# Copies out of PSUM moved from VectorE to ScalarE in the fp4 feed-forward stage of a hybrid block

**Profiler page.** The page is one execution under the profiler, slowest core; times in us unless marked ns, Lnnn a source line. Parts: engine busy times, 40 slices in busy tenths (PEclk is TensorE's granted clock), DMA queues, the critical chain, the costliest instruction groups (busy, mean ns, idle before and its releaser), DMA issues.

```text
span 6370.8 us, 48089 instructions; the slowest of 8 cores (6343.7 to 6370.8 us)
## 1 busy us (share of the span) xinstructions
PE 2735.9 (43%) x14344; PEld 1353.2 (21%) x14344; DVE 3957.6 (62%) x4225; ACT 1098.4 (17%) x1327; POOL 203.1 (3%) x296
## 2 busy tenths in 40 slices
PE   0133333333333233435353467766776424434343
PEld 0022222222221111212121222222222212212121
DVE  0477877777776567483837455446455475665845
ACT  0222222122122000000000136601663000000000
POOL 0001111110110000000000000000000000000000
PEclk9955565555555667767676789978898767766776
DMA  7011111111111112122221000010001112121223
GB/s 127 19 38 40 40 40 40 40 40 34 39 38 32 50 55 75 55 81 65 81 65 53 28 7 1 1 40 14 1 1 47 53 48 89 56 71 45 75 65 121
DMA packets 278305, 303.93 MB, mean 48 GB/s; under 512 B 98202, under 2 KB 213658, under 8 KB 277794
## 3 DMA queue, kind: packets, MB, share of 16 engines
q1 hardware_dynamic: 258242, 236.33, 12.5%
q0 software_dynamic: 19808, 64.53, 4.3%
HBM read 266.15 MB, written 38.27 MB: 48 GB/s over the span
## 4 chain that ended last, share of the span: by engine, by line
DVE 51%; PE 25%; DMA 8%; issue 6%; ACT 6%; SPq 2%; DVEq 1%; another core or an unknown queue 0%; ACTq 0%; PEldq 0%; POOL 0%; POOLq 0%; PEld 0%
PE PS L1068 5%; PE PS L1072 5%; DVE bigB L1690 3%; DMA bigB<-wuT_scr 3%; ACT med L1667 3%; PE PS L322 2%; PE PS L1623 2%; DVE bigA L1172 2%; DVE bigA L1189 2%; DVE bigA L1176 2%; DVE bigA L1187 2%; DVE qcol L1122 2%; DVE bigB L816 2%; PE PS L1638 2%; DMA bigA<-wdT_scr 2%
## 5 line engine op out<-in xcount | busy, mean ns | idle before, releaser
L1667 ACT ACTIVATE med<-PS 128x1024 bf16<-128x1024 f32 x512 | 524.6, 1025 | 755.0 <-PE PS L1638 595.8
L1087 DVE TENSOR_TENSOR bigC<-PS,bigB 128x512 bf16<-128x512 f32 (+1 forms) x192 | 124.3, 647 | 760.4 <-ACT bigB L1080 757.7
L1080 ACT ACTIVATE bigB<-PS 128x512 bf16<-128x512 f32 (+1 forms) x192 | 107.9, 562 | 2169.6 <-PE PS L1072 2169.5
L322 PE MATMUL PS<-c_eye,bigA 128*128 128x128 bf16 (+1 forms) x1120 | 121.6, 282 | 802.2 <-DVE bigA L1203 340.9
L1638 PE MATMUL PS<-med 128*128 128x512 bf16 x1024 | 321.5, 406 | 182.3 <-ACT med L1667 115.6
L1068 PE MATMUL PS<-bigB,med 128*128 128x512 bf16 (+1 forms) x768 | 288.3, 387 | 203.5 <-DMA bigB<-wuT_scr 203.5
L1022 PE MATMUL PS<-bigA,bigB 128*128 128x512 bf16 x944 | 265.8, 412 | 116.4 <-DMA bigA<-wdT_scr 84.0
L322 PE MATMUL PS<-c_eye,bigB 128*128 128x128 bf16 (+1 forms) x608 | 59.5, 270 | 593.4 <-DVE bigB L1203 590.8
L1068 PE MATMUL PS<-med 128*128 128x512 bf16 x768 | 300.0, 391 | 17.8 <-DVE xres L557 15.7
L1072 PE MATMUL PS<-med 128*128 128x512 bf16 x768 | 299.1, 389 | 0.0
L1072 PE MATMUL PS<-bigB,med 128*128 128x512 bf16 (+1 forms) x768 | 287.0, 386 | 0.0
(11 more groups left out here) (209 smaller groups left out, 6268.8 us busy)
## 6 DMA issues: line engine op xcount, KB each, us to landing
bigA<-wdT_scr SPq DMA_DIRECT2D x236, 256.0 KB, 2.8
bigB<-wdT_scr SPq DMA_DIRECT2D x116, 256.0 KB, 2.9
med<-wgT_scr SPq DMA_DIRECT2D x24, 1024.0 KB, 10.3
med<-wuT_scr SPq DMA_DIRECT2D x24, 1024.0 KB, 11.7
bigB<-wgT_scr SPq DMA_DIRECT2D x16, 1024.0 KB, 5.5
bigB<-wuT_scr SPq DMA_DIRECT2D x16, 1024.0 KB, 8.1
bigC<-wg POOLq DMA_DIRECT2D x44, 256.0 KB, 3.0
bigC<-wu POOLq DMA_DIRECT2D x44, 256.0 KB, 3.1
```

Of the source, the lines that this page charges most:

```text
L322: self.t(lambda t, sap=sap, i=i: t.transpose(self.bankb(bank)[0:prow, i * 128:(i + 1) * 128], sap, self.CST["eye128"][:]), inc=(i == n - 1))
L1667: self.s(lambda s, sb=sb, ptb=ptb: s.activation(out=ptb, in_=self.PS[:, sb * 512:(sb + 2) * 512], func=AF.Exp, scale=0.125), inc=True)
```

**Starting point.**

| what | before |
|---|---|
| time, median of 2 runs | 6399.16 us (6373.74 and 6424.58) |
| the profiled execution, time | 6372.36 us |
| the profiled execution, span of the slowest core | 6370.8 us |
| spans of the 8 cores | 6343.7 to 6370.8 us |
| granted TensorE clock, mean of each core | 0.712 to 0.718 |
| VectorE busy | 3957.6 us (62%) |
| TensorE busy | 2735.9 us (43%) |
| ScalarE busy | 1098.4 us (17%) |
| chain that ended last | VectorE 51%, TensorE 25%, DMA 8%, issue 6%, ScalarE 6% |

**Reference program.**

```python
def fp4_quant_dequant(x):            # blocks of 16 along the last dim
    scale = jnp.maximum(jnp.max(jnp.abs(xb), axis=-1, keepdims=True) / 6.0, 1e-12)
    idx = jnp.searchsorted(_MID, jnp.abs(xb / scale))
    return (_GRID[idx] * jnp.sign(xb / scale) * scale).reshape(shape)

def fp4_linear(x, w):
    return jnp.einsum('bsk,nk->bsn', fp4_quant_dequant(x), fp4_quant_dequant(w))

def ffn(x, w_gate, w_up, w_down):    # H, I = 1024, 2816
    h = silu(fp4_linear(x, w_gate)) * fp4_linear(x, w_up)
    return fp4_linear(h, w_down)

x = x + attn_a(layernorm(x))         # gated delta rule
x = x + ffn(layernorm(x))
x = x + attn_b(layernorm(x))         # softmax attention
x = x + ffn(layernorm(x))
```

**Patch.** The copies of the transposed blocks in `emit_xq` and `hquant` are done by ScalarE in place of VectorE. The tokens and waits follow: the projections wait for ScalarE's copies, `down_pass` waits for VectorE and for ScalarE, and the second pass of `emit_xq`, which reuses the buffer of the quantised tiles, waits on VectorE for all TensorE work emitted so far.

```diff
@@ emit_xq
             for pi in range(2):
                 self.w8("vector", guard)
+                if pi == 1:
+                    self.w8("vector", self.em.tok("tensor"))
                 self.ln_apply(tiles[2 * pi], xn_t(0))
                 self.ln_apply(tiles[2 * pi + 1], xn_t(1))
                 self.quant_tile(xn_pair, xq_pair, 2048, src_f32=True)
...
                     self.transpose8([xq_t(half)[:, c * 128:(c + 1) * 128]
                                      for c in range(8)],
-                                    4 + (i % 2), dst3, "vector")
-            self._tok_xqT = self.em.tok("vector")
+                                    4 + (i % 2), dst3, "scalar")
+            self._tok_xqT = self.em.tok("scalar")
@@ hquant
                 self.transpose8(
                     [hq_t(p)[:, (lo + c) * 128:(lo + c + 1) * 128]
                      for c in range(cnt)],
-                    4 + (bi % 2), hqT_g(i)[:, lo * 128:(lo + cnt) * 128], "vector")
+                    4 + (bi % 2), hqT_g(i)[:, lo * 128:(lo + cnt) * 128], "scalar")
@@ down_pass
             self.w8("tensor", self.em.tok("vector"))
+            self.w8("tensor", self.em.tok("scalar"))
```

**Forecast.** VectorE was taken to set the pace. Three groups of 15.1 us and one of 13.5 us give 58.8 us per stage, 118 us for two: 6372 to about 6255 us; forecast 6260 us, range 6225 to 6320 us.

**After the run.** The kernel now needs 2.0% less time.

The kernel after the change took 6257.3 us (median of 11 runs, 6244.87 to 6323.28) against 6391.16 us before (median of 10 runs measured beside them, 6373.74 to 6450.06). The ratio is 0.9796, with a 95% interval of 0.9755 to 0.9836: the change saves about 2%, and the interval reaches to both sides of that mark.

The account below looks back on a forecast made before the run.

Parts of the forecast that it names:

- Three gaps of 3.8 us per group: Between quantisations of hidden tiles: three gaps of 3.8 us per group of four tiles leave VectorE's path, about 11 us.
- Copies and residual updates side by side in front of the second down pass: After the fourth quantisation: the down pass follows in an estimated 4.6 us in place of 7.2 us.
- 1.6 us more where the next group's inputs are transposed: At the next group's inputs: VectorE waits for transposes alone, no longer copying for 1.49 us, which gives back 1.6 us.
- Nothing at the start of the projections: At the gate and up projections: nothing counted, as copies get longer while the residual updates move beside them.
- The new wait of the second pass costs nothing: VectorE's added wait for TensorE in the second pass costs nothing, since TensorE's down pass had ended that wait anyway.
- Sum 118 us: Both feed-forward stages together: 58.8 us saved in each, 118 us in all, from 6372 us to about 6255 us.
- The bound of 2%: Whole kernel: 6271 us is two per cent below before; chance 0.54 faster by over 2%, 0.43 within, 0.03 slower.
- The way to the other side: Before every down pass and projection: copies end last, 128 copies taking 0.32 us more add 41 us, 6413 us.

**Why the prediction was right.**

The main cause: VectorE, whose quantisations fill nearly all of the time between the gate and up projections and the second down pass, stopped after each hidden tile for TensorE's transposes and for its own three copies, and no longer does. The gap between two quantisations fell from 3.81 to 0.10 us, and the stretch from the end of the projections to the second down pass from 163.80 to 150.05 us, in each of eight groups: 110 of the 123 us that the two feed-forward stages became shorter. Of one such gap of 3.8 us before the change (core 1) 1.94 us were the copies themselves and 1.76 us VectorE's stand for the transposes and between the copies. That less work on VectorE is not enough, and that it must not wait for the copies, was shown on the chip: with all copies on ScalarE but VectorE waiting for them, VectorE's busy time was as low as after the change (3872.5 against 3872.4 us; before 3957.6 us), and the kernel's mean span was 6400 us, above the 6357 us of before. What VectorE would gain by keeping the copies and doing them later, behind the next quantisation, was not tried.

- **Three gaps of 3.8 us per group, 11 us.** Right: 3 x (3.81 - 0.10) = 11.1 us. With the copies of the hidden tiles alone on ScalarE the gap was 0.12 us, and the lowest time fell from 6374 to 6270 us.
- **Copies and residual updates side by side in front of the second down pass, estimated at 4.6 us in place of 7.2 us.** Right: 4.77 us, from 7.31 us. The trace shows TensorE there waiting for ScalarE's last copy and no longer for the residual updates. Together with the three gaps, 13.5 us were forecast and 13.75 us measured.
- **1.6 us more where the next group's inputs are transposed.** Somewhat too much: from the second down pass to the next input quantisation 4.07 us became 2.97 us, 1.1 us. The term took both copies (1.49 us and a handover) as standing behind the transposes. VectorE's first copy had begun 0.28 us before TensorE ended the second block, so this part was never on the path, and a handover of about 0.2 us from TensorE to VectorE stays.
- **Nothing at the start of the projections.** Somewhat too little: from the end of the input quantisation to the projections 4.73 us became 4.01 us, 0.72 us. The residual updates that moved beside the copies were worth more there than the longer copies cost. In six handovers these two misses, -3 and +4.3 us, nearly cancel. With the inputs' copies alone on ScalarE the two handovers gave 11.0 us, too little for the times to show (ratio 0.9977, interval 0.9936 to 1.0017).
- **The new wait of the second pass costs nothing.** Against before this holds: VectorE stood for TensorE at this place before as well, 2.77 us in the mean of the 48 handovers on all cores (the 5.27 us of the prediction is the longest of them), and the next quantisation now comes 1.1 us sooner behind the down pass. But VectorE stands longer here than before, 4.20 us in the mean: its first normalisation of the inputs now begins 1.7 us ahead of the down pass (5535.98 against 5537.69 us), where the two began together (5622.89 and 5623.04 us). By the code only the last two steps of an input quantisation write the buffer that the wait guards. An estimate from the 4.20 us: with the wait in front of those two steps up to 6 x 4.20 = 25 us might be had. It was not tried.
- **Sum 118 us, from 6372 to about 6255 us, and a forecast of 6260 us.** Measured 123 us in the stages, 126 us in the mean span (the other 3 us are mostly the attention between the stages, where nothing was changed and whose length differs by up to 12 us from core to core), 6257 us. That 6260 us lies within 3 us of 6257 us is in part luck: the sum was taken off 6372 us, the single profiled execution, and off the median of before, 6391 us, it leaves 6273 us; the saving by the medians was 134 us. The bound of 2% was rightly named as near: the ratio is 0.9796.
- **The way to the other side, copies that end last, 6413 us.** Its condition came true and its price did not. ScalarE's copy does take 1.01 us against 0.69 us, and TensorE does stand for it, on one core in front of 13 of 16 down passes (21.7 us in all) and of all eight starts of the projections. But this way counted only the longer copies; what VectorE gained by going on was more. Where VectorE was made to wait for the copies as well, the kernel took 6418 us, 44 us above the lowest time of before. That is near the 41 us of this way, but the cost lay in VectorE's gaps too, which it had not counted: a gap grew from 3.81 to 4.59 us.

The granted clock has hardly a part in the gain: the projections, the part of the stages in which TensorE works longest without VectorE's quantisations, took 109.66 us before and 109.54 us after, at mean granted clocks of the cores of 0.712 to 0.718 and 0.716 to 0.722.

The Trainium skill, page "Perfetto Trace Analysis", section "Optimizing Scalar/DVE Operations", says that VectorE is faster where it has a performance mode, and that moving work to ScalarE may still pay when VectorE is saturated. This case agrees so far that the copy is shorter on VectorE, 0.69 against 1.01 us, and that moving it paid all the same; which mode the copy ran in no run here shows. VectorE's busy share was 62% of the span before and after, and what paid was to take the stop out of its order of work. The Trainium skill, page "VectorE: DVE Perf Modes", section "The TRN2 errata — SBUF-src ops pay a fixed extra latency per instruction", gives formulas for a copy out of PSUM; an estimate by them for 1024 elements is 658 ns on VectorE (with its factor for a performance mode at 2) and 997 ns on ScalarE. The traces have 692 and 1012 ns, a little above both, and these are the figures that count here.

**What to carry to other kernels.**

A short copy on the engine that sets the pace costs its duration and the wait for what it copies as well: here 1.9 us of copies stood in gaps of 3.8 us, and the rest was TensorE and handovers. Moving such a copy to an idle engine paid here though it takes half as long again there, because the pacing engine waits for nothing that the copy makes; look at what its next instruction needs, and price the gap from the end of one piece of work to the start of the next. After such a change look for what now ends level: before, the first down pass ended 4.3 us ahead of the third quantisation, and now the two end within some 0.1 us of each other in the mean (from 1.6 us ahead to 2.4 us behind), so that the lead of TensorE at this place is used up.

**What the runs showed of the hardware.**

The granted clock of TensorE can move between stretches of one execution: on one core of one run two stretches of projections with the same matmuls took 127.4 us at 0.74 and 112.9 us at 0.85. In the second the clock was at 1.2 GHz (0.5) for a part and at 2.4 GHz (1.0) for the rest. In the first it stood for some 71 us at neither of these two levels but at 0.81. The profiled executions of the kernels before and after have no such stretch on any core. The times of one kernel differ by more than 10 us from execution to execution (6244.87 to 6323.28 us after the change), so a change of some 10 us was not to be had from them here. The handovers in the trace repeat much more closely: in all 64 groups of before the first of the three gaps between two quantisations lay between 3.91 and 4.13 us, the second between 3.80 and 3.81 us, the third between 3.18 and 3.81 us.
